# Moving VectorE's side work into the gap between a unit's product and its remainder, in a four-layer conditional kernel

## The chip, the cores and the metric

The kernel runs on one core of a Trainium2 chip. The metric is the device time of one execution in microseconds (us), the median of three runs. TensorE does the matmuls, ScalarE activations and copies, VectorE and GpSimd elementwise work; SyncE issues all DMAs. In the profile they are PE (PEld is its weight load), ACT, DVE, POOL and SP.

## The reference, cut to what matters

Four layers, each added to its input; x is 128 batches of 32 tokens of 128 features, cond is 128x8, all float32.

```
dense_w = top-2 softmax weights of cond, normalised              # per batch
x = x + sum_e dense_w[:,e] * mlp(x, skill_e) + mlp(x, shared)    # mlp: (gelu(x@gate) * (x@up)) @ down, inner 512
x = x + x@W_base.T + b + 2 * sum_e cond[:,e] * (x @ As_e.T) @ Bs_e.T
x = x + x @ (sum_g cond[:,g] * weight_g * mask).T + bias
x = x + mlp3(x, expert argmax(cond))                             # silu, inner 256, with biases
```

## The kernel before, in words

Float32 products are made of two halves: a rounded part ("hi") and a remainder ("lo", the value minus its hi), and three matmuls hi·hi, hi·lo, lo·hi (`split_product`, line 1196 in the profile whatever it computes). Weights and activations are split on the chip.

**Shared stage.** 32 units, one for each group of 512 tokens (8) and quarter of the inner width (4). A unit is: gate and up on TensorE (six matmuls), `gelu` on ScalarE (L560), `mul` on VectorE (L886, the product, in PSUM), `hi` on ScalarE (L566), `lo` on VectorE (L890), down on TensorE (three matmuls). Each engine has its own program, in order; semaphores join them. TensorE does gate and up of unit n+2 (up waits for lo of unit n) and then down of unit n. VectorE also adds a finished group (`shared_result`, L895), between mul and lo at units 6, 10, ... 30. After lo, VectorE runs the routing, a few small dependent instructions at most units from 3 to 19 (`route_...`; `step` waits for each instruction's own end), and the slot tables at units 27 and 30. Meanwhile ScalarE rounds the eight experts' weights in halves of 768 columns (`expert_hi`, L573) at units 3 to 25, GpSimd subtracts in four parts of 384 columns (L444), and SyncE writes hi and lo of each expert to a scratch in HBM (L345, 1.5 MB) and loads the raw weights of a later one (L341, 0.75 MB) into one of three buffers. A new expert can be rounded only when the write of the one three before has landed.

**Between the stages.** TensorE waits for the tables, issues 22 dummy matmuls (`keep_busy`, L1203) and three small ones, and then waits for tile 0's tokens and weights. SyncE waits until all experts are written and then reads the expert of tile 0 (L368).

**Routed stage.** 28 tiles of 12 slots (384 columns), four units each, with the same chain: gelu L580, mul L901, hi L585, lo L905. At a tile's third unit VectorE writes the result of the tile before (L911) between mul and lo. GpSimd copies the next tile's rows (L458) and adds results to the residual (L468). For tiles 1 to 15 VectorE calls `prepare(first + c)` after lo in each unit: one instruction or two that prepare a later layer: mask and three bfloat16 parts of layer 2's weights in halves (`w2_...`, L997 to L1009), small sums of cond, layer 1's weights, and remainders of layer 3's weights (L977) in every second unit from tile 8. `late_step` waits for the instruction's own end. These tiles are written out; the other twelve run in a loop of two. SyncE, in its loop over tiles t, reads tile t's expert (1.5 MB, three buffers, waiting for tile t-3 to be done), issues layer 3's raw weights at tiles 4 to 11, writes the parts of layer 2's weights to HBM at 7 to 9 and reads them back stacked at 11 to 16. The first use of the stack is after the last tile.

Then come layers 1 to 3 and the output (from 300.8 us), whose code the change does not touch.

Of the kernel before, what the change touches and what calls it, by code (L numbers as in the profile page):

```python
# [23 lines left out]
ALU = mybir.AluOpType  # L24
# [68 lines left out]
PREP_FIRST, PREPARED = 1, 16  # L93

W3_FIRST = 8
# [28 lines left out]
def build(nc, consts_d, cond_d, xt_d, w0_d, w1_d, cond_er_d, b1_d, w2_d, mask_d, condt_d, b2_d, w3_d, b3_d, out_d):  # L124
# [3 lines left out]
    with ExitStack() as ctx:  # L128
# [193 lines left out]
        def _(sp):  # L322
# [12 lines left out]
            def stage_expert(e):  # L335
                buf = (e + 1) % STAGES
                if e == 2:
                    sp.wait_ge(ws_lo, 2)
                if e >= STAGES:
                    sp.wait_ge(wx_lo, 4 * (e - STAGES + 1))  # L340
                sp.dma_start(stage[:, buf, :], w0_d[e]).then_inc(ld_w[buf], 16)  # L341

            def write_expert(e):
                sp.wait_ge(wx_lo, 4 * (e + 1))
# [83 lines left out]
        def _(pool):  # L428
# [108 lines left out]
        def _(act):  # L537
# [30 lines left out]
            def expert_hi(e, half):  # L568
# [4 lines left out]
                ins = act.copy(wx[:, e % BUFS, 0, half * W0 // 2:(half + 1) * W0 // 2],  # L573
                               stage[:, buf, half * W0 // 2:(half + 1) * W0 // 2])
                if half == 1:
                    ins.then_inc(wx_hi, 1)
# [12 lines left out]
            for n in range(VS):  # L589
# [139 lines left out]
        def _(dve):  # L729
# [184 lines left out]
            for n in range(VS):  # L914
# [3 lines left out]
                lo(n, n % 2)  # L918
# [16 lines left out]
                if n == 27: route_tables()  # L935
                if n == 30: route_gathered_weights()
# [54 lines left out]
            def of_half(half):  # L991
                return slice(half * E // 2, (half + 1) * E // 2)

            def w2_masked(half):
                dve.wait_ge(ld_late, late_inputs)
                h = of_half(half)
                late_step(dve.tensor_tensor(w2raw[:, h, :], w2raw[:, h, :], mask[:, None, :].to_broadcast([P, E // 2, F]), ALU.mult))  # L997

            def w2_part(k, half):
                h = of_half(half)  # L1000
                ins = dve.tensor_copy(w2p[:, k, h, :], w2raw[:, h, :])
                if k == 2 and half == 1:
# [4 lines left out]
            def w2_rest(k, half):  # L1007
                h = of_half(half)
# [20 lines left out]
            def prepare(i):  # L1029
# [4 lines left out]
                elif i < 6: w2_masked(i - 4)  # L1034
                elif i < 16:
                    k, what, half = (i - 6) // 4, (i - 6) // 2 % 2, i % 2
                    if what == 0: w2_part(k, half)
                    else: w2_rest(k, half)
                elif i == 16: y_part(0)
                elif i == 17: y_rest(0)  # L1040
                elif i == 18: y_part(1)
                elif i == 19: y_rest(1)
                elif i == 20: y_part(2)
                elif i == 21: y_first()
                elif i == 22: y_second()
                elif i == 23: y_third()
                elif i == 24: er_part()
                elif i == 25: w1_hi()
                elif i == 26: w1_rest()
                else:  # L1050
                    n = i - 4 * (W3_FIRST - PREP_FIRST)
                    if n >= 0 and n % 2: w3_lo_part(n // 4, n // 2 % 2)
# [462 lines left out]
```

## Time and profile before

| what | us |
|---|---|
| median of three runs (lowest, highest) | 422.12 (421.76, 422.15) |
| profiled execution, its own time | 421.34 |
| its span, first to last instruction | 419.5 |
| shared stage, from unit 3's steps to the end of TensorE's matmuls | 21.4 to 94.9 |
| first matmul of a routed tile | 102.26 |
| last routed mul starts | 300.82 |

An engine's busy time says little by itself here: all stages are chains through three engines. The rows below give stretches, waits and single instructions; a start time is counted from the span's begin.

### The profile page before, as it was taken

To read this page: it belongs to the slowest core of one execution; us is meant where nothing else is said; L and a number is where in the kernel's file an instruction comes from. 1 tells how busy PE (TensorE), PEld (TensorE's weight loads), DVE (VectorE), ACT (ScalarE), POOL (GpSimd) and SP (SyncE) were. 2 spreads that over 40 slices of the span, in tenths; PEclk is the share of its full clock that TensorE was granted. 3 is DMA by queue.
4 is the path that set the end of the run, shared out by engine and by line. 5 is a ranking of instruction groups with operands and counts; after the bars stand their busy time and mean duration, and the time that the engine had idled before them with its cause. 6 is when DMAs were issued, how large, how long until landed. Compare 5 with 4: busy or idle time off the path is not lost.

```text
span 419.5 us, 9418 instructions
## 1 busy us (share of the span) xinstructions
PE 378.7 (90%) x2289; PEld 319.5 (76%) x2289; DVE 300.0 (72%) x603; ACT 243.9 (58%) x591; POOL 242.2 (58%) x917
## 2 busy tenths in 40 slices
PE   6788886998998899999999999999989997999955
PEld 3566554774977778888888999999847775999955
DVE  3687778672777777777777677677686774888853
ACT  5655654751443444566555555555675656999952
POOL 1563464434267647677676776867448522488960
PEclk9889999999999999999999999999989998999996
DMA  7907897557575599799896576674061053698805
GB/s 267 368 8 265 252 360 244 224 226 309 198 279 195 199 302 288 284 307 214 314 204 252 205 285 212 238 286 166 2 243 46 2 227 156 271 368 356 360 0 200
DMA packets 17763, 96.27 MB, mean 229 GB/s; under 512 B 5186, under 2 KB 5738, under 8 KB 12906
## 3 DMA queue, kind: packets, MB, share of 16 engines
q1 hardware_dynamic: 17738, 95.98, 63.4%
q8 instruction: 10, 0.16, 0.2%
q14 instruction: 15, 0.12, 0.1%
HBM read 62.36 MB, written 15.47 MB: 186 GB/s over the span
## 4 chain that ended last, share of the span: by engine, by line
DVE 35%; ACT 18%; PE 17%; issue 16%; POOL 6%; POOLq 3%; DMA 1%; DVEq 1%; SPq 1%; ACTq 0%
DVE ps L901 14%; PE ps L1196 11%; ACT hidden_hi L585 11%; POOL residual L526 5%; DVE ps L886 4%; ACT hidden_hi L566 3%; DVE hidden_lo L905 3%; DVE hidden_lo L890 3%; ACT gelu_out L580 2%; DVE w_hi_lo L977 2%; PE ps L1372 2%; PE ps L1466 1%; ACT w_bot L649 1%; POOLq L518 1%; DMA b<-in_b_layer 1%
## 5 line engine op out<-in xcount | busy, mean ns | idle before, releaser
L1196 PE MATMUL ps<-tile_x,expert_weights 128*128 128x384 f32 x672 | 148.5, 345 | 10.2 <-DVE hidden_lo L905 8.0
L1196 PEld LDWEIGHTS ps<-tile_x,expert_weights 128*128 128x128 f32 x672 | 114.0, 188 | 28.2 <-DVE hidden_lo L905 23.5
L468 POOL TENSOR_TENSOR residual<-residual,tile_out 128x32 f32 x336 | 76.3, 269 | 61.7 <-DVE tile_out L911 61.7
L585 ACT CAST hidden_hi<-ps 128x384 fp32r<-128x384 f32 x112 | 53.9, 481 | 94.3 <-DVE ps L901 92.7
L905 DVE TENSOR_TENSOR hidden_lo<-ps,hidden_hi 128x384 fp32r<-128x384 f32 x112 | 62.4, 557 | 48.5 <-ACT hidden_hi L585 46.1
L1196 PE MATMUL ps<-hidden_hi,expert_weights 128*128 128x384 f32 x224 | 75.6, 338 | 1.0 <-DVE hidden_lo L905 1.0
L458 POOL CAST tile_x<-x_hi_lo 128x64 fp32r x336 | 63.4, 244 | 18.1 <-issue 17.8
L901 DVE TENSOR_TENSOR ps<-gelu_out,ps 128x384 f32<-128x384 f32 x112 | 62.3, 556 | 8.3 <-PE ps L1196 6.5
L1196 PE MATMUL ps<-x_hi_lo,shared_weights 128*128 (+1 forms) x192 | 56.3, 421 | 13.0 <-DVE hidden_lo L890 10.6
L580 ACT ACTIVATE gelu_out<-ps 128x384 f32<-128x384 f32 x112 | 55.7, 497 | 6.6 <-PE ps L1196 6.6
L1196 PEld LDWEIGHTS ps<-x_hi_lo,shared_weights 128*128 128x128 f32 x192 | 36.4, 196 | 27.5 <-DVE hidden_lo L890 16.3
L526 POOL TENSOR_TENSOR residual<-residual,tile_out 128x32 f32 x168 | 39.5, 272 | 18.5 <-ACT tile_out L696 13.1
L444 POOL TENSOR_TENSOR expert_weights<-weight_stage,expert_weights 128x384 fp32r<-128x384 f32 x32 | 31.9, 1030 | 30.7 <-ACT expert_weights L573 30.7
L1196 PEld LDWEIGHTS ps<-hidden_hi,expert_weights 128*128 128x128 f32 x224 | 42.1, 188 | 1.7 <-DVE hidden_lo L905 1.7
L1196 PE MATMUL ps<-tile_x,tile_weights 128*128 128x256 f32 x276 | 38.3, 290 | 2.3 <-issue 2.1
L566 ACT CAST hidden_hi<-ps 128x512 fp32r<-128x512 f32 x32 | 18.8, 587 | 34.1 <-DVE ps L886 31.6
L1196 PEld LDWEIGHTS ps<-tile_x,tile_weights 128*128 128x128 f32 x276 | 35.5, 196 | 3.2 <-issue 3.1
L1196 PE MATMUL ps<-hidden_lo,expert_weights 128*128 128x384 f32 x112 | 37.7, 337 | 0.0
L890 DVE TENSOR_TENSOR hidden_lo<-ps,hidden_hi 128x512 fp32r<-128x512 f32 x32 | 22.1, 691 | 16.8 <-ACT hidden_hi L566 16.3
L1196 PE MATMUL ps<-hidden_hi,shared_weights 128*128 128x512 f32 x64 | 26.1, 408 | 0.0
L886 DVE TENSOR_TENSOR ps<-gelu_out,ps 128x512 f32<-128x512 f32 x32 | 22.1, 690 | 2.2 <-PE ps L1196 1.8
L686 ACT ACTIVATE silu_out<-ps,tile_weights 128x256 f32<-128x256 f32 x46 | 21.8, 479 | 3.0 <-PE ps L1196 2.1
(163 smaller groups left out, 531.8 us busy)
## 6 DMA issues: line engine op xcount, KB each, us to landing
expert_weights<-expert_weights_split SPq DMA_DIRECT2D x28, 1536.0 KB, 6.6
tile_weights<-w_hi_lo SPq DMA_DIRECT2D x23, 770.5 KB, 4.3
expert_weights_split<-expert_weights SPq DMA_DIRECT2D x8, 1536.0 KB, 8.7
weight_stage<-in_w_layer SPq DMA_DIRECT2D x8, 768.0 KB, 5.5
w_hi_lo<-in_w_layer SPq DMA_DIRECT2D x8, 384.0 KB, 7.6
x_raw<-in_x_feature SPq DMA_DIRECT2D x4, 512.0 KB, 6.0
x_slots<-in_x_feature SPq DMA_DIRECT2D x1, 2048.0 KB, 7.7
out<-out_rows SPq DMA_DIRECT2D x8, 256.0 KB, 2.0
```

Source lines behind the costliest of these rows:

```text
L444: pool.tensor_tensor(wx[:, e % BUFS, 1, a:b], stage[:, (e + 1) % STAGES, a:b], wx[:, e % BUFS, 0, a:b].bitcast(F32), ALU.subtract).then_in ...
L458: last = pool.tensor_copy(xs[:, par, :, q, :], xt[:, bass.ds(rows[q], 1), :, :].rearrange("p a k s -> p (a k) s"))
L468: last = pool.tensor_tensor(row, row, zs[:, par, q, :], ALU.add)
L526: last = pool.tensor_tensor(row, row, zs3[:, par, q, :], ALU.add)
L566: act.copy(hh[:, c, :], bank(2 * c + 1)).then_inc(f_hi, 1)
L580: act.activation(gt[:, c, 0:NT], bank(2 * c, NT), ACT.Gelu_apprx_tanh).then_inc(f_gelu, 1)
L585: act.copy(hh[:, c, 0:NT], bank(2 * c + 1, NT)).then_inc(f_hi, 1)
L886: dve.tensor_tensor(bank(2 * c + 1), gt[:, c, :], bank(2 * c + 1), ALU.mult).then_inc(f_mul, 1)
L890: dve.tensor_tensor(hl[:, c, :], bank(2 * c + 1), hh[:, c, :].bitcast(F32), ALU.subtract).then_inc(f_lo, 1)
L901: dve.tensor_tensor(bank(2 * c + 1, NT), gt[:, c, 0:NT], bank(2 * c + 1, NT), ALU.mult).then_inc(f_mul, 1)
L905: dve.tensor_tensor(hl[:, c, 0:NT], bank(2 * c + 1, NT), hh[:, c, 0:NT].bitcast(F32), ALU.subtract).then_inc(f_lo, 1)
L1196: last = pe.matmul(out, w[a], m[b], start=start and n == 0, stop=stop and n == 2)
```

## The change

- VectorE's route steps run between a unit's mul and its lo (lo is moved behind them). The tables go from units 27 and 30 to 22 and 23; TensorE's small matmuls that make them (L1255, L1256) go from ahead of group 6 to ahead of group 5.
- An expert's weights are rounded in thirds of 512 columns at units 3 to 22, and GpSimd subtracts in six parts of 256 columns; each third is signalled. `keep_busy` goes from 22 to 6.
- In the routed tiles, `prepare` runs between mul and lo, in three units of a tile (not the third, which has the result). The work on layer 2's weights is in quarters; the span is tiles 1 to 19 (`PREPARED` 20, written out) and layer 3's weights are rounded from tile 11 on (`W3_FIRST`).
- SyncE writes layer 2's parts at tiles 13 to 15 and reads the stack at 16 to 21; the stack's transfer is written with a row's 8192 elements as one dimension.

```diff
-PREP_FIRST, PREPARED = 1, 16
-W3_FIRST = 8
+PREP_FIRST, PREPARED = 1, 20
+W3_FIRST = 11
...
-                sp.dma_start(wstk[row:row + E * parts, :, :],
-                             w2_split[0:parts, :, 64 * half:64 * half + 64].rearrange("k g o t -> (k g) o t")).then_inc(w2_stack, 16)
+                sp.dma_start(wstk[row:row + E * parts, :, :].rearrange("p o t -> p (o t)"),
+                             w2_split[0:parts, :, 64 * half:64 * half + 64].rearrange("k g o t -> (k g) (o t)")).then_inc(w2_stack, 16)
...
-                if 7 <= t < 10:
-                    split_out(t - 7)
+                if 13 <= t < 16:
+                    split_out(t - 13)
...
-                if 11 <= t < 17:
-                    n = t - 11
+                if 16 <= t < 22:
+                    n = t - 16
                     stack_in(n // 3, 3 - n % 3)
...
             for e in range(E):
-                pool.wait_ge(wx_hi, e + 1)
-                for part in range(4):
-                    a, b = part * W0 // 4, (part + 1) * W0 // 4
+                for part in range(6):
+                    if part % 2 == 0:
+                        pool.wait_ge(wx_hi, 3 * e + part // 2 + 1)
+                    a, b = part * W0 // 6, (part + 1) * W0 // 6
...
-                for half in range(2 * E):
-                    if n == 3 + 3 * half // 2:
-                        expert_hi(half // 2, half % 2)
+                for third in range(3 * E):
+                    if n == 3 + 5 * third // 6:
+                        expert_hi(third // 3, third % 3)
...
                 mul(n, n % 2)
                 if n >= 6 and n % 4 == 2:
                     shared_result((n - 6) // 4)
-                lo(n, n % 2)
+
                 if n == 3: route_counts()
...
-                if n == 27: route_tables()
-                if n == 30: route_gathered_weights()
+                if n == 22: route_tables()
+                if n == 23: route_gathered_weights()
+                lo(n, n % 2)
...
                     if c == 2:
                         routed_result(t - 1, 1 - par)
+                    elif first is not None:
+                        prepare(first + min(c, 2))
                     lo_tile(v, c % 2)
-                    if first is not None:
-                        prepare(first + c)
...
-                tile(t, t % 2, 4 * (t - PREP_FIRST))
+                tile(t, t % 2, 3 * (t - PREP_FIRST))
...
-            keep_busy(22, bank(7), kb[:, 0:P], kb[:, :])
+            keep_busy(6, bank(7), kb[:, 0:P], kb[:, :])
```

## Rows read from the trace of the kernel before

**Rows 1.** Windows: stretch, its length, busy of each engine, PEclk, DMA share, GB/s.

```profile
21.40:73.00 51.60, 41.80 (x160) 29.81 (x158) 41.55 (x82) 28.06 (x48) 25.54 (x25) 0.97 0.67 229
94.90:102.30 7.40, 5.37 (x27) 2.35 (x26) 1.59 (x3) 0.59 (x1) 4.47 (x24) 1.00 0.77 297
110.70:225.20 114.50, 106.27 (x546) 92.25 (x545) 87.83 (x179) 58.78 (x136) 75.37 (x355) 1.00 0.79 255
225.20:300.80 75.60, 75.23 (x420) 71.24 (x418) 54.58 (x107) 41.09 (x94) 53.09 (x268) 1.00 0.56 208
```

**Rows 2.** Waits over the span: us in total, times, longest.

```profile
DVE hidden_lo L905 <- ACT hidden_hi L585: 46.1, 84, 0.6
...
DVE hidden_lo L890 <- ACT hidden_hi L566: 16.3, 25, 0.7
```

**Rows 3.** Timeline, VectorE, unit 8's steps: start, length, instruction.

```profile
36.54 0.29 DVE L815 TENSOR_TENSOR prod<-route_scratch,onehots 128x8 f32<-128x8 f32 x1
36.87 0.93 DVE L816 TENSOR_TENSOR prod<-route_scratch,onehots 128x8 f32<-128x8 f32 x1
37.84 0.94 DVE L817 TENSOR_TENSOR prod<-route_scratch,onehots 128x8 f32<-128x8 f32 x1
38.81 0.70 DVE L886 TENSOR_TENSOR ps<-gelu_out,ps 128x512 f32<-128x512 f32 x1
```

**Rows 4.** Timeline, GpSimd, the expert's remainder beside those steps.

```profile
34.83 3.92 POOL L444 TENSOR_TENSOR expert_weights<-weight_stage,expert_weights 128x384 fp32r<-128x384 f32 x4 [5.25 <-ACT expert_weights L573]
```

**Rows 5.** Page, part 2: GB/s moved in 40 equal slices.

```profile
GB/s 267 368 8 265 252 360 244 224 226 309 198 279 195 199 302 288 284 307 214 314 204 252 205 285 212 238 286 166 2 243 46 2 227 156 271 368 356 360 0 200
```

**Rows 6.** Timeline, all engines, from the last expert to tile 0.

```profile
83.43 0.83 ACT L573 CAST expert_weights<-weight_stage 128x768 fp32r<-128x768 f32 x1
...
84.34 3.94 POOL L444 TENSOR_TENSOR expert_weights<-weight_stage,expert_weights 128x384 fp32r<-128x384 f32 x4 [2.82 <-ACT expert_weights L573]
...
88.30 0.33 SPq L345 DMA_DIRECT2D expert_weights_split<-expert_weights  x1
...
95.25 4.92 PE L1203 MATMUL ps<-constants_bf 128*128 128x512 bf16 x22 [0.34 <-DVE slot_weight L880]
95.52 1.41 SPq L368 DMA_DIRECT2D expert_weights<-expert_weights_split  x3
...
102.26 0.94 PE L1196 MATMUL ps<-tile_x,expert_weights 128*128 128x384 f32 x4 [1.68 <-POOL tile_x L458]
```

**Rows 7.** Timeline, VectorE, a routed unit with a prepared step.

```profile
129.18 0.56 DVE L901 TENSOR_TENSOR ps<-gelu_out,ps 128x384 f32<-128x384 f32 x1
130.29 0.56 DVE L905 TENSOR_TENSOR hidden_lo<-ps,hidden_hi 128x384 fp32r<-128x384 f32 x1 [0.55 <-ACT hidden_hi L585]
130.76 0.68 DVE L1009 TENSOR_TENSOR w_raw<-w_raw,w_parts 128x512 f32<-128x512 f32 x1
131.48 0.56 DVE L901 TENSOR_TENSOR ps<-gelu_out,ps 128x384 f32<-128x384 f32 x1
```

**Rows 8.** Timeline, VectorE, a routed unit without one.

```profile
166.88 0.55 DVE L901 TENSOR_TENSOR ps<-gelu_out,ps 128x384 f32<-128x384 f32 x1
167.98 0.56 DVE L905 TENSOR_TENSOR hidden_lo<-ps,hidden_hi 128x384 fp32r<-128x384 f32 x1 [0.55 <-ACT hidden_hi L585]
168.45 0.55 DVE L901 TENSOR_TENSOR ps<-gelu_out,ps 128x384 f32<-128x384 f32 x1
```

**Rows 9.** Timeline, VectorE: first mul of tile 1 and of tile 20.

```profile
110.69 0.56 DVE L901 TENSOR_TENSOR ps<-gelu_out,ps 128x384 f32<-128x384 f32 x1 [0.25 <-issue]
...
251.08 0.56 DVE L901 TENSOR_TENSOR ps<-gelu_out,ps 128x384 f32<-128x384 f32 x1 [0.17 <-issue]
```

**Rows 10.** Groups by form: busy us, mean ns of one, idle before.

```profile
L1009 DVE TENSOR_TENSOR w_raw<-w_raw,w_parts 128x512 f32<-128x512 f32 x4 | 2.7, 681 | 0.0
...
L977 DVE TENSOR_TENSOR w_hi_lo<-w_hi_lo 128x384 fp32r<-128x384 f32 x16 | 9.3, 580 | 0.0
```

**Rows 11.** DMA from 195 to 245 us, with three reads of the stack.

```profile
DMA packets 1189, 12.82 MB, mean 256 GB/s; under 512 B 164, under 2 KB 164, under 8 KB 164
```

More of the change, by code:

```diff
@@ L566, in hi, with expert_hi @@
                 act.copy(hh[:, c, :], bank(2 * c + 1)).then_inc(f_hi, 1)
-            def expert_hi(e, half):
+            def expert_hi(e, third):
                 buf = (e + 1) % STAGES
@@ L572, in expert_hi @@
                     act.wait_ge(wx_out[e % BUFS], 16 * (e // BUFS))
[L573 to L576, printed above, removed]
+                a, b = third * W0 // 3, (third + 1) * W0 // 3
+                act.copy(wx[:, e % BUFS, 0, a:b], stage[:, buf, a:b]).then_inc(wx_hi, 1)
             def gelu_tile(v, c):
@@ L988, in w1_rest, with of_part, w2_masked, w2_part @@
                 dve.tensor_tensor(w1[:, 1, :], w1raw[:, :], w1[:, 0, :].bitcast(F32), ALU.subtract).then_inc(w1_lo, 1)
-            def of_half(half):
-                return slice(half * E // 2, (half + 1) * E // 2)
-            def w2_masked(half):
+            def of_part(q):
+                return slice(q * E // 4, (q + 1) * E // 4)
+            def w2_masked(q):
                 dve.wait_ge(ld_late, late_inputs)
[L996 to L1000, printed above, removed]
+                h = of_part(q)
+                late_step(dve.tensor_tensor(w2raw[:, h, :], w2raw[:, h, :], mask[:, None, :].to_broadcast([P, E // 4, F]), ALU.mult))
+            def w2_part(k, q):
+                h = of_part(q)
                 ins = dve.tensor_copy(w2p[:, k, h, :], w2raw[:, h, :])
-                if k == 2 and half == 1:
+                if k == 2 and q == 3:
                     ins.then_inc(w2_parts, 3)
@@ L1005, in w2_part, with w2_rest @@
                     late_step(ins)
-            def w2_rest(k, half):
-                h = of_half(half)
+            def w2_rest(k, q):
+                h = of_part(q)
                 late_step(dve.tensor_tensor(w2raw[:, h, :], w2raw[:, h, :], w2p[:, k, h, :], ALU.subtract))
@@ L1033, in prepare @@
                 elif i == 3: bias_columns()
[L1034 to L1052, printed above, removed]
+                elif i < 8: w2_masked(i - 4)
+                elif i < 28:
+                    k, what, q = (i - 8) // 8, (i - 8) // 4 % 2, i % 4
+                    if what == 0: w2_part(k, q)
+                    else: w2_rest(k, q)
+                elif i == 28: y_part(0)
+                elif i == 29: y_rest(0)
+                elif i == 30: y_part(1)
+                elif i == 31: y_rest(1)
+                elif i == 32: y_part(2)
+                elif i == 33: y_first()
+                elif i == 34: y_second()
+                elif i == 35: y_third()
+                elif i == 36: er_part()
+                elif i == 37: w1_hi()
+                elif i == 38: w1_rest()
+                elif i < 39 + 2 * E: w3_lo_part((i - 39) // 2, (i - 39) % 2)
             def tile(t, par, first=None):
@@ L1249, in _ @@
             pe.wait_ge(ws_lo, 2)
-            with pe.Fori(0, NG // 2 - 1) as i:
+            with pe.Fori(0, NG // 2 - 2) as i:
                 shared_group(2 * i, 0)
                 shared_group(2 * i + 1, 1)
+            shared_group(NG - 4, 0)
             pe.wait_ge(sel_done, 3)
@@ L1256, in _ @@
             pe.matmul(ps[:, 6, 0:N0], kc[:, C_ONE:C_ONE + P], selw[:, 0, :], start=True, stop=True).then_inc(slots_done, 1)
+            shared_group(NG - 3, 1)
             shared_group(NG - 2, 0)
```

4 lines of the change are left out of this document (2 added, 2 removed).

## The prediction, made before the changed kernel was run

> **What bounds the kernel now.** I read the windows by stage first, then the waits, then the timeline where the waits point. In the shared stage from 21.4 to 73.0 us TensorE works 41.8 of 51.6 us; from 110.7 to 225.2 it works 106.3 of 114.5, and from 225.2 to 300.8 it works 75.2 of 75.6, at a granted clock of 0.97 to 1.00 throughout [rows 1]. So the last tiles run at TensorE's own pace, and in the two stretches that hold VectorE's side work something else sets it. The waits say what: VectorE stands 46.1 us, 84 times, ahead of the routed lo and 16.3 us, 25 times, ahead of the shared lo, each time until ScalarE's hi is done [rows 2]. That is 0.55 and 0.65 us a unit in which VectorE has nothing to do, while its side work comes later, behind lo, where it holds up the next mul. One unit shows it. Its mul starts at 129.18, its lo at 130.29, the prepared step at 130.76, the next mul at 131.48: 2.30 us [rows 7]. Without a prepared step the same chain takes 168.45 - 166.88 = 1.57 us [rows 8]. TensorE needs about that: the 75.6 us from tile 16 on are 12 tiles of four units, 1.575 us each [rows 1]. The two paces are balanced, so a step taken off the chain is time won, down to this floor.
>
> **Prepared steps of the routed tiles (term C).** Without a step lo starts 1.10 us after mul [rows 8], because hi ends then; the next instruction behind a mul or a lo can start 0.47 us after it (168.45 - 167.98). A prepared step placed there starts at 0.47 and has until 1.10: 0.63 us. What goes there? The 512-column subtraction took 0.681 us and would not fit; it is now 256 columns. The trace shows no 256-column one: half of 0.681 is 0.34, the 384-column step took 0.580 [rows 10], and I take 0.43, with 0.58 as the upper end. Layer 3's remainders keep 384 columns, 0.580: 0.47 + 0.58 = 1.05, still ahead of 1.10. A third unit, where the result sits in the gap, gets no step. So each prepared unit should take 1.57 to 1.58 us. From tile 1's first mul to tile 20's there are 251.08 - 110.69 = 140.4 us [rows 9]; in the new kernel these 19 tiles are 76 units of 1.58, 120.1 us. **C = -20.3**; the four tiles that leave VectorE's loop are in this. The cover is thin, 0.05 us: a step that is 0.1 us later puts 0.1 us on lo, and on TensorE's next up behind it. With 0.1 on all 55 steps C is -15; the other end is TensorE's 1.56, -21. Could the quarters cost more than they hide? There are twelve instructions more; if none were hidden, at 0.43 against 0.681 for half as many, about 2 us.
>
> Moved with it: the writes of layer 2's parts and the reads of the stack go six and five tiles later on SyncE's queue, behind the expert of their tile. The parts are ready at prepare's step 27, tile 10's first unit; SyncE comes to tile 13's write only after tile 10 is done, so its wait adds nothing. The stack is used after tile 27, and its last read goes at 21: six tiles of 6.3 us. Nobody else waits for either. Expert reads, 1.57 MB a tile, now come every 6.3 us, 250 GB/s; with layer 3's 0.39 MB at tiles 4 to 11 it is 312 GB/s, below the 371 that a slice reached [rows 5]. ScalarE's rounding for layer 3 moves three tiles later and keeps its lead of two tiles or more on VectorE.
>
> **Route steps of the shared stage (term A).** Eighteen units carry steps; at 6, 10, 14 and 22 the added group already fills the gap. Fourteen gaps of 0.65 us [rows 2] are 9.1 us, if each step stretch is as long. The floor is TensorE's idle time there, 51.6 - 41.8 = 9.8 us [rows 1]. Against it stands the lock-step of VectorE and GpSimd [rows 3, 4]. Unit 8 has three products of 128x8 values; the first takes 0.29 us, the next two 0.93 and 0.94. They end at 37.80 and 38.78, and GpSimd's four parts of 0.98 us, started at 34.83, end at 37.77 and 38.75: each step stood until a part of GpSimd was over. The new parts have 256 columns, by proportion 0.65 us, and I take 0.70, so a held step loses 0.3 us less. But GpSimd does the same work in a shorter stage: busy 25.5 of 51.6 us now [rows 1], it will be busy some two thirds of the time, so more steps meet it. I let the two cancel: **A = -9**. Bounds: -12, the floor with 2 us won behind 73.0 and from shorter holds; -1, if one half of the 43 route steps (counted in the code) is held 0.4 us longer than now, 8 us. The tables at unit 22 add to a unit whose gap is full what they no longer add at 27.
>
> The Trainium skill, page "SBUF — State Buffer", section "Who interferes with whom", has the rule: VectorE and GpSimd share one port pair under an exclusive lock, and a VectorE instruction with two SBUF inputs and a GpSimd instruction that reads SBUF shut each other out until the one that began is done. The 0.93 and 0.94 agree. By this rule the steps gain less than the gap offers, since lo, which every unit needs, now stands behind a held step; its case is the first rival. By the rule alone, with that half held, the sum below would be about 8 us smaller.
>
> **Between the stages (term B).** From 94.9 to 102.26 TensorE spends 7.4 us: 0.34 waiting, 4.92 in 22 dummy matmuls, 1.68 idle ahead of tile 0's first matmul, the rest in three small ones [rows 6]. Sixteen dummies fewer are 16/22 of 4.92, 3.6 us. The 1.68 are put down to GpSimd's copies, but the expert's read was issued at 95.52 and I hold it to be the one that came last. Does it come earlier? Now ScalarE starts the last half at 83.43 (unit 25), GpSimd ends its four parts at 88.28, the write goes at 88.30, the read at 95.52, tile 0 starts at 102.26: 18.8 us [rows 6]. In the new kernel the last third is at unit 22, three units or 6.3 us earlier in the stage; behind it come 0.6 us of copy and two parts of 0.7 instead of 4.85, so 16.0 us. In the old scale the weights are there at 77.1 + 16.0 = 93.1, and TensorE wants them at 94.9 + 2.1 = 97.0: 3.9 us to spare, and the 1.68 go too. **B = -5.2**. Its cover is the DMA: an expert costs a load and a write, 2.36 MB, every 2.5 units of some 2.3 us, 410 GB/s, above the best slice of 371 [rows 5]; at 371 it takes 6.4 instead of 5.75 us, and five experts fall 3.2 us behind. That fits the 3.9, barely. If ScalarE must stand for a buffer, all behind it on ScalarE, gelu and hi, stands too: B's other end is 0.
>
> **The sum.** 421.34 (the profiled execution, 1.84 over its span of 419.5) - 9.0 - 5.2 - 20.3 = 386.8. The median of the runs, 422.12, is 0.78 above the profiled one, so I say 388.
>
> **The stack in one run a row** I cost at nothing. From 195 to 245 us the DMA queues carried 1189 packets, 164 of them under 512 B, and three of the six reads of the stack are in it [rows 11]. Runs of 256 B (one output row of 128 bfloat16) would be 3072 packets for those 768 KB. They are long already; this edit changes the text of a transfer that the queue cuts the same way.
>
> **Rivals.** (1) The lock and the DMA eat the shared gain: A = -1 and B = -4, with C as forecast: 422.1 - 25.3 = 397. For it: two of three steps held [rows 3], and the 410 GB/s. Against: holds are a third shorter. (2) The prepared steps are late by 0.1 us each, C = -15: 393. For it: 0.05 us of cover. Against: the 384-column step took 0.580 beside GpSimd and the mul of the same width 0.55 to 0.56 [rows 10, 8], so GpSimd's short instructions of this stage hardly hold it. (3) All goes down to TensorE's floor: A = -12, B = -6, C = -21, 383. (4) Slower: the new form of the stack's transfer is served by one of 16 DMA engines. Its 1.5 MB at 371/16 = 23 GB/s take 67 us, and the expert reads of those six tiles need 4.2 us each on that engine, 25 more: 92 us where the six tiles take 38. That is 54 us lost against 34.5 won, 441 us; on two engines it is 33 + 25 - 38 = 20, and the kernel is still faster, so it decides only at one engine. Against it: the runs exist now [rows 11], and TensorE does not idle there.
>
> **Chances.** Forecast 0.53; rival 1 0.20; rival 2 0.10; rival 3 0.11; both 1 and 2 (402) 0.02; rival 4 0.03; gains that cancel to under 0.2% 0.01. A change of 0.2%, 0.8 us, is about what a measurement of this kernel can tell. Faster: 0.96, same 0.01, slower 0.03. The range goes from 381, past rival 3, to 401, past rival 1; the forecast's own is 384 to 392.
>
> **What the new profile would show.** C right: mul to mul 1.57 to 1.60 us in tiles 1 to 19, the wait of lo for hi gone where a step stands, TensorE's wait for lo near zero. A right: TensorE's last matmul ahead of the dummies ends near 86 us instead of 94.9; wrong if steps of 0.7 us end with GpSimd's parts in most units and lo starts over 1.4 us behind mul. B right: first routed matmul at about 88 us, six dummies ahead of it, under 0.5 us of idle; wrong if ScalarE waits for the write of an expert or TensorE stands at tile 0. The forecast as a whole is wrong above all if the lock holds steps twice as often as I allow, or if TensorE, now without pauses, is granted a lower clock than the 1.00 that its last 75.6 us had [rows 1].

## The result, and the profile after

The changed kernel took 389.72 us (median of four runs, 388.3 to 390.61), the kernel before on the same chip 421.94 (421.56 to 422.15): a ratio of 0.9235, 95% interval 0.9211 to 0.926. The forecast was 388. The profiled execution took 390.61 us with a span of 388.8; before it was 421.34 and 419.5, so 30.7 us went where the sum had 34.5. Medians and ranges here and below take in all runs of a kernel, while the ratios leave out the few that lie over 1.5% above its fastest.

Line numbers have moved: in the new kernel the shared mul, hi and lo are L885, L567, L889, the routed ones L900, L584, L904, the matmuls L1194, the dummies L1201. The windows of the new kernel (stretch, length, busy of PE, PEld, DVE, ACT and POOL, granted clock, DMA share, GB/s), to be read against [rows 1]:

```profile
19.20:62.50 43.30, 38.48 (x154) 27.71 (x152) 40.48 (x82) 30.19 (x57) 32.77 (x44) 1.00 0.77 310
86.00:89.00 3.00, 2.93 (x16) 1.65 (x16) 1.30 (x2) 0.61 (x2) 0.00 (x0) 1.00 1.03 438
96.20:171.00 74.80, 74.67 (x419) 71.13 (x418) 63.02 (x140) 41.43 (x95) 56.84 (x274) 1.00 0.77 279
171.00:217.00 46.00, 45.98 (x261) 44.42 (x260) 43.49 (x88) 30.57 (x71) 39.38 (x171) 1.00 0.94 281
217.00:228.00 11.00, 8.25 (x46) 7.72 (x45) 5.88 (x13) 4.57 (x10) 7.23 (x38) 1.00 0.92 257
228.00:271.00 43.00, 42.91 (x245) 41.58 (x244) 31.32 (x61) 23.59 (x54) 28.41 (x144) 1.00 0.52 193
```

TensorE now works without a pause from 96.2 us to 217 and from 228 to 271. Between them, from 217 to 228, it works 8.25 of 11 us: a hole that the kernel before did not have. The waits over the whole span (us, times, longest), against [rows 2]:

```profile
DVE hidden_lo L904 <- ACT hidden_hi L584: 27.6, 67, 0.7
...
DVE hidden_lo L889 <- ACT hidden_hi L567: 9.0, 16, 0.7
```

Part of both gaps is filled: 46.1 us became 27.6, and 16.3 became 9.0. The landmarks, each the start of a mul in the two timelines, say where the time was won:

| stretch | won, us | forecast |
|---|---|---|
| up to unit 31's mul (95.11 before, 85.91 after) | 9.2 | 9.0 (A) |
| from there to tile 0's first mul (103.67, 89.57) | 4.9 | 5.2 (B) |
| tile 0 (to 110.69, 96.25) | 0.3 | 0 |
| tiles 1 to 19 (to 251.08, 220.44) | 16.2 | 20.3 (C) |
| tiles 20 to 27 and the rest | 0.1 | 0 |

Of the 9.2 us, 0.85 was there before any moved step had run: unit 3's mul starts at 19.40 before and at 18.55 now. From 14.8 to 20.5 us the granted clock was 0.70 in the profile before and 1.00 in the new one, so this part belongs to two executions and not to the change. Two kernels below with the same shared stage and the slow start (all 22 dummies, and the prepared steps behind lo; unit 3 at 19.41) have unit 31's mul at 86.76 and 86.73. Like with like, A won 8.4 us.

**The boundary.** Timeline of the new kernel from the last shared matmuls to tile 0, against [rows 6]:

```profile
86.34 0.98 PEld L1201 LDWEIGHTS ps<-constants_bf 128*128 128x128 bf16 x6 [0.27 <-issue]
86.57 1.24 PE L1201 MATMUL ps<-constants_bf 128*128 128x512 bf16 x5
...
87.97 0.25 PE L1325 MATMUL ps<-constants,b_rows 40*128 40x40 f32 x1
88.15 1.00 PEld L1194 LDWEIGHTS ps<-tile_x,expert_weights 128*128 128x128 f32 x6
88.15 1.31 PE L1194 MATMUL ps<-tile_x,expert_weights 128*128 128x384 f32 x6
```

Six weight loads of dummies (one matmul record is missing), three small matmuls, and tile 0 starts without idle time ahead of it: the 1.68 us are gone. Its expert's read was issued at 78.04 and took 6.9 us, so it was there 3.2 us before it was wanted.

**The route steps.** Timeline of VectorE in the unit with the three products, against [rows 3], and GpSimd's parts beside them, against [rows 4]:

```profile
31.17 0.69 DVE L885 TENSOR_TENSOR ps<-gelu_out,ps 128x512 f32<-128x512 f32 x1
31.76 0.16 DVE L814 TENSOR_TENSOR prod<-route_scratch,onehots 128x8 f32<-128x8 f32 x1
31.96 0.66 DVE L815 TENSOR_TENSOR prod<-route_scratch,onehots 128x8 f32<-128x8 f32 x1
32.65 0.67 DVE L816 TENSOR_TENSOR prod<-route_scratch,onehots 128x8 f32<-128x8 f32 x1
33.35 0.69 DVE L889 TENSOR_TENSOR hidden_lo<-ps,hidden_hi 128x512 fp32r<-128x512 f32 x1
```
```profile
24.90 8.39 POOL L445 TENSOR_TENSOR expert_weights<-weight_stage,expert_weights 128x256 fp32r<-128x256 f32 x12
```

Twelve parts in 8.39 us are 0.70 each, as the working had it (all 48 have a mean of 0.749). The held products take 0.66 and 0.67 instead of 0.93 and 0.94. They still push lo: it starts 2.18 us behind mul here, where unit 31, without steps, has 1.35 (85.91 to 87.26). Over the stage, the 45 route and table instructions took 19.1 us before and 20.1 now; 13 of them were longer than 0.5 us, now 19 are, but the long ones are shorter (0.73 us in the mean, from 0.88). In 16 of the 32 units lo starts over 1.4 us behind mul, and these delays come to 11.6 us. So some 8.5 of the 20.1 us lie hidden beside hi, about what A won like with like.

**The routed units.** Two neighbouring instructions tell the first loss. Timeline of VectorE, a prepared unit of tile 4 in the new kernel, against [rows 7, 8]:

```profile
115.56 0.55 DVE L900 TENSOR_TENSOR ps<-gelu_out,ps 128x384 f32<-128x384 f32 x1
116.02 0.29 DVE L1001 CAST w_parts<-w_raw 128x256 bf16<-128x256 f32 x1
...
116.72 0.56 DVE L904 TENSOR_TENSOR hidden_lo<-ps,hidden_hi 128x384 fp32r<-128x384 f32 x1 [0.42 <-ACT hidden_hi L584]
117.20 0.55 DVE L900 TENSOR_TENSOR ps<-gelu_out,ps 128x384 f32<-128x384 f32 x1
```

The step is over at 116.31, 0.41 us before lo starts. ScalarE's hi runs from 116.14 for 0.48, to 116.62. Yet lo starts 1.16 us behind mul and the unit takes 1.64, not 1.57. Of the 76 units from tile 1 to tile 19, 31 take 1.64 or 1.65, and 43 take 1.57 to 1.59. The 31 have a step with `late_step`, whose wait for the step's own end stands ahead of lo; the units with layer 3's remainders, 0.55 to 0.69 us long but without that wait, are among the 43. So are the seven other units whose last step has no such wait.

The remaining two are one unit of 1.99 in tile 6 and the second loss, tile 19's last unit of 3.52 us. TensorE's timeline there, then SyncE's queue, then the DMA of the 6 us behind tile 20's read (the last number of an issue is us to landing):

```profile
216.89 0.34 PE L1194 MATMUL ps<-hidden_hi,expert_weights 128*128 128x384 f32 x1
218.98 1.31 PE L1194 MATMUL ps<-tile_x,expert_weights 128*128 128x384 f32 x6 [1.75 <-DMA expert_weights<-expert_weights_split]
```
```profile
208.03 0.33 SPq L368 DMA_DIRECT2D expert_weights<-expert_weights_split  x1
208.41 0.43 SPq L378 DMA_DIRECT2D w_stack<-layer_weight_parts  x1
```
```profile
DMA packets 128, 1.42 MB, mean 237 GB/s; under 512 B 17, under 2 KB 17, under 8 KB 17
...
expert_weights<-expert_weights_split SPq DMA_DIRECT2D x1, 1536.0 KB, 10.7
```

The read of tile 20's expert goes out at 208.03 and is wanted at about 217.1, so it has 9 us; it took 10.7. From 96 to 180 us the same reads took 6.7 in the median, from 180 to 230, beside the stack's reads, 9.1. Tile 21's came late too, with a unit of 2.49.

The account of C: 76 units at 1.575 are 119.7 us; 31 units with 0.069 each add 2.1, the unit of 1.99 adds 0.4, the stand 1.9: 124.2, and the timeline has 124.19. The cause of the 1.99 stays open: there too lo comes late (1.51 us behind mul) behind a step of 0.40 with a wait, but the unit takes 1.64 in the kernel with the route steps behind lo, where that wait stands as well.

### The profile page after: what moved, and what is told of

Read it like the earlier page. It is cut to its first block, busy times and chain, and to the rows that moved or that the text cites. A ratio compares the mean times of both kernels' runs of the same rounds, so it can differ in the third digit from the quotient of the medians.

```text
span 388.8 us, 9405 instructions
## 1 busy us (share of the span) xinstructions
PE 360.3 (93%) x2271; PEld 315.7 (81%) x2273; DVE 300.8 (77%) x615; ACT 244.8 (63%) x599; POOL 247.5 (64%) x933
## 4 chain that ended last, share of the span: by engine, by line
PE 43%; DVE 19%; issue 12%; ACT 10%; POOL 6%; DMA 4%; POOLq 3%; SPq 1%; DVEq 1%; ACTq 0%
PE ps L1194 36%; DVE ps L900 7%; POOL residual L527 6%; ACT hidden_hi L584 5%; DVE ps L885 3%; DMA expert_weights<-expert_weights_split 3%; PE ps L1372 2%; PE ps L1466 2%; ACT w_bot L648 2%; DVE hidden_lo L904 1%; POOLq L519 1%; DMA b<-in_b_layer 1%; ACT hidden_hi L567 1%; POOLq L527 1%; PE ps L1201 1%
## 5 line engine op out<-in xcount | busy, mean ns | idle before, releaser
L1194 PE MATMUL ps<-tile_x,expert_weights 128*128 128x384 f32 x672 | 138.0, 340 | 2.9 <-DMA expert_weights<-expert_weights_split 2.7
L1194 PEld LDWEIGHTS ps<-tile_x,expert_weights 128*128 128x128 f32 x672 | 115.2, 188 | 9.8 <-issue 3.4
L584 ACT CAST hidden_hi<-ps 128x384 fp32r<-128x384 f32 x112 | 53.8, 481 | 75.7 <-DVE ps L900 74.1
L904 DVE TENSOR_TENSOR hidden_lo<-ps,hidden_hi 128x384 fp32r<-128x384 f32 x112 | 62.5, 558 | 30.4 <-ACT hidden_hi L584 27.6
L459 POOL CAST tile_x<-x_hi_lo 128x64 fp32r x336 | 65.8, 249 | 21.7 <-issue 21.2
L1194 PE MATMUL ps<-hidden_hi,expert_weights 128*128 128x384 f32 x224 | 75.4, 337 | 1.0 <-DVE hidden_lo L904 1.0
L900 DVE TENSOR_TENSOR ps<-gelu_out,ps 128x384 f32<-128x384 f32 x112 | 62.1, 555 | 4.6 <-ACT gelu_out L579 3.5
L1194 PE MATMUL ps<-x_hi_lo,shared_weights 128*128 128x512 f32 (+1 forms) x192 | 53.9, 408 | 7.8 <-DVE hidden_lo L889 5.4
L1194 PEld LDWEIGHTS ps<-x_hi_lo,shared_weights 128*128 128x128 f32 x192 | 35.0, 188 | 21.2 <-DVE hidden_lo L889 10.4
L1194 PEld LDWEIGHTS ps<-hidden_hi,expert_weights 128*128 128x128 f32 x224 | 42.0, 188 | 1.7 <-DVE hidden_lo L904 1.7
L445 POOL TENSOR_TENSOR expert_weights<-weight_stage,expert_weights 128x256 fp32r<-128x256 f32 x48 | 34.3, 749 | 11.6 <-ACT expert_weights L575 11.6
L1194 PE MATMUL ps<-tile_x,tile_weights 128*128 128x256 f32 x276 | 36.7, 282 | 2.9 <-issue 1.8
L1194 PE MATMUL ps<-hidden_lo,expert_weights 128*128 128x384 f32 x112 | 37.6, 336 | 0.0
L1194 PEld LDWEIGHTS ps<-tile_x,tile_weights 128*128 128x128 f32 x276 | 34.0, 188 | 3.6 <-issue 3.6
L567 ACT CAST hidden_hi<-ps 128x512 fp32r<-128x512 f32 x32 | 18.8, 588 | 24.5 <-DVE ps L885 24.4
L889 DVE TENSOR_TENSOR hidden_lo<-ps,hidden_hi 128x512 fp32r<-128x512 f32 x32 | 22.1, 690 | 9.5 <-ACT hidden_hi L567 9.0
L1194 PE MATMUL ps<-hidden_hi,shared_weights 128*128 128x512 f32 x64 | 25.2, 394 | 0.0
L1144 DVE TENSOR_TENSOR hidden_lo<-ps,hidden_hi 128x512 fp32r<-128x512 f32 x23 | 15.9, 692 | 8.5 <-ACT hidden_hi L690 8.5
```

The lines of the kernel that those rows point to most:

```text
L445: pool.tensor_tensor(wx[:, e % BUFS, 1, a:b], stage[:, (e + 1) % STAGES, a:b], wx[:, e % BUFS, 0, a:b].bitcast(F32), ALU.subtract).then_in ...
L459: last = pool.tensor_copy(xs[:, par, :, q, :], xt[:, bass.ds(rows[q], 1), :, :].rearrange("p a k s -> p (a k) s"))
L567: act.copy(hh[:, c, :], bank(2 * c + 1)).then_inc(f_hi, 1)
L584: act.copy(hh[:, c, 0:NT], bank(2 * c + 1, NT)).then_inc(f_hi, 1)
L889: dve.tensor_tensor(hl[:, c, :], bank(2 * c + 1), hh[:, c, :].bitcast(F32), ALU.subtract).then_inc(f_lo, 1)
L900: dve.tensor_tensor(bank(2 * c + 1, NT), gt[:, c, 0:NT], bank(2 * c + 1, NT), ALU.mult).then_inc(f_mul, 1)
```

## The experiments

Three theories for the 4.1 us missing in C were put against each other: the wait ahead of lo (W); the stack's reads, which make expert reads late (S); and, as a rival to both, the lock of VectorE and GpSimd or the new form of the transfer. A and B were tested by undoing them. Each kernel is the changed one with the edit shown. "Won" and "lost" are against the changed kernel's first profile unless another is named.

### The changed kernel again

> The changed kernel unaltered, as the mark for the next three on the same chip. Expected: 388 to 391 us, with TensorE standing 2 to 3 us in all at the first matmuls of tiles 20 and 21 until an expert's read lands.

394.54 us (389.01 to 397.58), ratio 0.931 [0.9255, 0.9364]. 388 to 391 was expected: the profiled run (389.12 us) lies in it, the median does not. The profile shows the stand at tile 19's end once more, a unit of 3.06 us with 1.64 of waiting (2 to 3 was expected), and the last mul at 269.71. So runs of one kernel lie several us apart, and differences of 3 us are read from stretches of the profiles, not from medians.

### The wait ahead of the next step

```diff
             def late_step(ins, now=False):
...
                 ins.then_inc(late, 1)
-                dve.wait_ge(late, lates[0])
+                if now:
+                    dve.wait_ge(late, lates[0])
...
             def prepare(i):
+                if 0 < i < 39:
+                    dve.wait_ge(late, lates[0])
```

> A prepared step's wait for its own end is moved from right behind it (where lo carries it together with its wait for ScalarE's hi) to ahead of the next prepared step, one unit later. Theory W (the second wait on lo costs the 0.065 us by which prepared units take 1.64 and not 1.575 us): some 33 units at 1.575 us, 2.1 us faster than the changed kernel, about 387.5 us. Rival L (the port lock or the step's length makes those units longer): no change, 1.64 us stays.

388.08 us (386.02 to 390.13), ratio 0.9194 [0.9161, 0.9228]. VectorE's timeline, a unit of tile 3, to be read against the one above:

```profile
115.96 0.55 DVE L900 TENSOR_TENSOR ps<-gelu_out,ps 128x384 f32<-128x384 f32 x1
116.42 0.40 DVE L1002 CAST w_parts<-w_raw 128x256 bf16<-128x256 f32 x1
117.06 0.56 DVE L904 TENSOR_TENSOR hidden_lo<-ps,hidden_hi 128x384 fp32r<-128x384 f32 x1 [0.24 <-ACT hidden_hi L584]
117.53 0.55 DVE L900 TENSOR_TENSOR ps<-gelu_out,ps 128x384 f32<-128x384 f32 x1
```

The step is longer, 0.40, and ends nearer to lo, and still lo starts 1.10 us behind mul: the unit takes 1.57. All 75 units of tiles 1 to 19 but the last take 1.57 or 1.58. Tile 1 to tile 20 took 121.14 us against 124.19; 0.43 of the 3.05 is a shorter stand (3.09), the rest is the 31 units and the one of 1.99. W holds for the 31 units. That VectorE's step was too long, or held by GpSimd, falls: the step was over in both.

### The stack after the last expert

```diff
-                if 16 <= t < 22:
-                    n = t - 16
-                    stack_in(n // 3, 3 - n % 3)
+            for n in range(6):
+                stack_in(n // 3, 3 - n % 3)
             for done, count in ((er_done, 1), (w1_lo, 1)):
```

> The six reads of layer 2's stack are issued behind the last tile's expert read instead of at tiles 16 to 21. Theory S (the stack's reads delay the expert reads queued behind them): the stand at tiles 20 and 21 goes, 2.5 to 3.5 us faster than the changed kernel, 386 to 387 us. Rival (the stand is a late consequence of tiles that simply come faster than the experts can be read): same time, the stand stays at tile 20 or later. A third outcome: the reads now end too late for their first use after tile 27, and the time is longer by the wait there.

392.79 us (391.4 to 393.52), ratio 0.9308 [0.9283, 0.9332]. The stand at tile 20 is gone, no unit behind tile 6 is over 2 us and the last mul is at 267.98, 3.0 us earlier: S holds for the stand. But the time is not better. SyncE's queue and TensorE at the stack's first use, then the same use in the changed kernel:

```profile
252.49 2.43 SPq L378 DMA_DIRECT2D w_stack<-layer_weight_parts  x6
```
```profile
272.87 9.32 PE L1359 MATMUL ps<-cond_stack,w_stack 48*128 48x128 bf16 x104 [2.38 <-DMA w_stack<-layer_weight_parts]
```
```profile
273.46 7.58 PE L1360 MATMUL ps<-cond_stack,w_stack 48*128 48x128 bf16 x104
```

Six reads of 1.5 MB in all, issued from 252.49 to 254.92, hold TensorE until 272.87: some 18 us behind the last issue, with one expert read ahead of them. TensorE stood 2.38 us for them, and then the 104 matmuls of its row took 9.32 us where the changed kernel's took 7.58, at a granted clock of 0.63 and not 1.00. So the third outcome came, and its price is 2.4 us of waiting and 1.7 us in slower matmuls, more than the 3.0 us that were won.

### The stack's transfer in its old form

```diff
-  wstk[row:row + E * parts, :, :].rearrange("p o t -> p (o t)"), ... .rearrange("k g o t -> (k g) (o t)")
+  wstk[row:row + E * parts, :, :],                               ... .rearrange("k g o t -> (k g) o t")
```

> The stack's transfer is written as in the kernel before (rows, 64 outputs, 128 inputs), all else as in the changed kernel. Theory (the queue cuts both forms the same way): same time within 0.3 us, the same count of packets. Rival (the old form moves 256 B runs): some 6000 packets more and a longer stand at tiles 17 to 21, 2 us slower or more.

388.84 us (388.16 to 390.74), ratio 0.9217 [0.9193, 0.9242]. The page's DMA line of this kernel, the same as of the changed one to the last digit:

```profile
DMA packets 17765, 96.30 MB, mean 248 GB/s; under 512 B 5186, under 2 KB 5738, under 8 KB 12906
```

The packets are the same, as forecast, and the stand is there too (3.74 us at tile 19's end). The medians cannot show that the times agree within 0.3 us, but the 2 us of the rival and its 6000 packets did not come.

### The route steps behind lo

```diff
                     shared_result((n - 6) // 4)
+                lo(n, n % 2)
                 if n == 3: route_counts()
...
                 if n == 23: route_gathered_weights()
-                lo(n, n % 2)
```

> The changed kernel with the route steps and tables of the shared stage behind lo again; thirds, six parts, units of the tables and the routed tiles as changed. Theory A (the gap between mul and lo hides up to 0.65 us a unit): 8 to 10 us slower than the changed kernel, 398 to 400 us, unit 31's mul near 94 us. Rival (the gain of the stage is from shorter holds by GpSimd and the finer grain of the experts): under 3 us slower.

397.54 us (395.18 to 402.55), ratio 0.9404 [0.9339, 0.9469]. Unit 31's mul comes at 93.95, 8.0 us later. Its unit 3 starts at 18.58, like the changed kernel's, so of the 8.4 us that A won like with like, 8.0 belong to the place of the steps, and about 0.3 to the rest of the edit, measured with the steps behind lo (thirds, 256-column parts, earlier tables). In this profile tile 20's expert is in time, and the last mul is only 4.9 us late; why the stand was absent is not known.

### The prepared steps behind lo

```diff
-                    elif first is not None:
-                        prepare(first + min(c, 2))
                     lo_tile(v, c % 2)
+                    if first is not None and c != 2:
+                        prepare(first + min(c, 2))
```

> The changed kernel with the prepared steps of tiles 1 to 19 behind lo again, still three a tile and in quarters. Theory C (a step behind lo adds its length to the unit): some 55 steps of 0.3 to 0.55 us, 20 to 24 us slower than the changed kernel less the 2 to 3 us of the stand at tile 20 that slower tiles give back: 407 to 412 us. Rival (most of the stage's gain comes from other things, such as quarters or the expert reads): under 10 us slower.

407.54 us (407.26 to 408.03), ratio 0.9641 [0.9623, 0.9659]. Tile 1 to tile 20 takes 142.98 us instead of 124.19: 18.8 us from the place alone, even though the stand is absent here (an expert read has 7.5 us a tile). That is also 2.6 us more than the 140.39 of the kernel before, which had halves and not quarters behind lo: the smaller pieces cost more in sum, about the 2 us that the working allowed for, and have to be hidden to pay.

### All 22 dummies

```diff
-            keep_busy(6, bank(7), kb[:, 0:P], kb[:, :])
+            keep_busy(22, bank(7), kb[:, 0:P], kb[:, :])
```

> The changed kernel with 22 instead of 6 dummy matmuls ahead of tile 0. Theory B (TensorE itself sets the start of tile 0): 16 of 0.22 us, 3.6 us slower, 393 us. Rival (tile 0's weights come last and the dummies lie under that wait): 0 to 1 us slower.

395.62 us (392.54 to 396.16), ratio 0.9367 [0.935, 0.9383]. TensorE's timeline (one record of 22 is missing):

```profile
87.42 4.70 PE L1201 MATMUL ps<-constants_bf 128*128 128x512 bf16 x21
...
92.45 1.31 PE L1194 MATMUL ps<-tile_x,expert_weights 128*128 128x384 f32 x6
```

From unit 31's mul to tile 1's first it lost 4.30 - 0.85 = 3.45 us; 3.6 were reckoned for 16 dummies. The rest of B, 1.4 us, is about the wait for tile 0's operands, which the kernel before had (1.68) and neither of these two has.

### GpSimd's parts of 512 columns

```diff
-                for part in range(6):
-                    if part % 2 == 0:
-                        pool.wait_ge(wx_hi, 3 * e + part // 2 + 1)
-                    a, b = part * W0 // 6, (part + 1) * W0 // 6
+                for part in range(3):
+                    pool.wait_ge(wx_hi, 3 * e + part + 1)
+                    a, b = part * W0 // 3, (part + 1) * W0 // 3
...
-                                       ALU.subtract).then_inc(wx_lo, 1)
+                                       ALU.subtract).then_inc(wx_lo, 2)
```

> The changed kernel with GpSimd's remainders of an expert in three parts of 512 columns (1.28 us each) instead of six of 256 (0.70 us). Theory (a route step with both inputs in SBUF stands until GpSimd's instruction is over): some 15 steps are held 0.3 to 0.6 us longer, 4 to 8 us slower in the shared stage. Rival (the length of a part does not matter; GpSimd's sum falls from 34 to 31 us): 0 to 1 us faster.

393.38 us (391.53 to 395.67), ratio 0.9317 [0.9269, 0.9364]. GpSimd's group, then the three products in VectorE's timeline:

```profile
L444 POOL TENSOR_TENSOR expert_weights<-weight_stage,expert_weights 128x512 fp32r<-128x512 f32 x24 | 30.9, 1307 | 17.8 <-ACT expert_weights L574 17.8
```
```profile
34.00 1.16 DVE L813 TENSOR_TENSOR prod<-route_scratch,onehots 128x8 f32<-128x8 f32 x1
35.19 0.17 DVE L814 TENSOR_TENSOR prod<-route_scratch,onehots 128x8 f32<-128x8 f32 x1
35.40 0.17 DVE L815 TENSOR_TENSOR prod<-route_scratch,onehots 128x8 f32<-128x8 f32 x1
```

GpSimd's work is less in sum (30.9 us instead of 34.3), its parts are longer (1.307 us instead of 0.749), and a held product now takes 1.16. Unit 20's mul is at 66.2 instead of 62.5, and unit 31's at 89.61, 3.7 us late. 0.86 of the 3.7 was there at unit 3 already (19.41 against 18.55). So holds are paid by the length of GpSimd's part. Parts of 512 columns cost some 3 us against parts of 256; the 4 to 8 us expected were too much. The rule of the Trainium skill (page "SBUF — State Buffer", section "Who interferes with whom") says that the blocked instruction waits for the whole of the other one; 1.16 and 0.66 agree with it.

### The stack's reads two tiles apart

```diff
-                if 16 <= t < 22:
-                    n = t - 16
+                if 16 <= t < 28 and t % 2 == 0:
+                    n = (t - 16) // 2
```

> The six reads of the stack are issued at every second tile from 16 to 26 and not at every tile from 16 to 21; nothing else differs. Theory S (the stand of TensorE before tile 20's first unit, 3.52 us where a unit takes 1.58, and the 2.49 us at tile 21, come from stack reads issued so close together that expert reads behind them land late): the expert reads have two tiles for each stack read, no unit of the second stage is longer than 2.0 us on account of an expert, tile 20's first multiply lies 1.9 us earlier than in the changed kernel's profile (218.5) and the last one 2.8 us earlier (268.2). Rival (each stack read makes the one expert read behind it late, however far apart they are): one or more units of 2.5 to 3.5 us remain, at tiles 20 to 28, and the last multiply stays within 1 us of 271.0.

389.79 us (387.38 to 391.18), ratio 0.9229 [0.9203, 0.9254]. Tile 19's last unit takes 2.34 us instead of 3.52 and tile 21's is normal; the last mul is at 268.81, 2.2 us earlier. Neither theory had that: spreading takes most of the stand, and one expert read behind a stack read is still 0.9 us late.

### The same bytes in rows of 4 KB

```diff
-                sp.dma_start(wstk[row:row + E * parts, :, :]..., w2_split[0:parts, :, 64 * half:64 * half + 64]...)
+                for a in range(0, 64, 16):
+                    sp.dma_start(wstk[row:row + E * parts, a:a + 16, :]..., w2_split[0:parts, :, 64 * half + a:64 * half + a + 16]...)
...
-            pe.wait_ge(w2_stack, 16 * 2 * 3)
+            pe.wait_ge(w2_stack, 16 * 2 * 3 * 4)
```

> Each stack read is issued as four transfers of 4 KB a row and not as one of 16 KB a row, at the same places; the bytes are the same. Theory P (the expert reads are late because the stack's long rows, 16 to 48 of 16 KB in one read, hold the few DMA engines that carry them): shorter rows spread better, no unit longer than 2.0 us at tiles 19 to 21, last multiply 2.8 us earlier than 271.0. Rival (the bytes in the queue ahead of the expert read are what counts, in whatever rows): units of 2.5 to 3.5 us at tiles 19 to 21 stay, last multiply within 1 us of 271.0.

389.82 us (387.98 to 392.53), ratio 0.9241 [0.9211, 0.9272]. In its profile TensorE does not wait for an expert in the second stage. TensorE's timeline at tile 20, and the DMA from 208 to 214 us, which answers to the view of the changed kernel above:

```profile
216.69 0.34 PE L1195 MATMUL ps<-hidden_hi,expert_weights 128*128 128x384 f32 x1
217.15 1.30 PE L1195 MATMUL ps<-tile_x,expert_weights 128*128 128x384 f32 x6
```
```profile
DMA packets 257, 1.89 MB, mean 315 GB/s; under 512 B 51, under 2 KB 51, under 8 KB 129
...
expert_weights<-expert_weights_split SPq DMA_DIRECT2D x1, 1536.0 KB, 9.2
```

The same bytes are ordered at the same places, and 1.89 MB move in the 6 us instead of 1.42; tile 20's read takes 9.2 us instead of 10.7 and is just in time. The last mul is at 268.29, 2.7 us earlier, as theory P had it. But these 6 us are the place where the changed kernel had fallen behind. Windows over the whole stretch of the stack: the changed kernel, this one, and the kernel with the stack behind the last expert, which reads no stack here:

```profile
183.00:217.00 34.00, 33.98 (x194) 33.01 (x192) 32.49 (x65) 22.70 (x53) 30.16 (x130) 1.00 0.95 276
183.00:217.00 34.00, 34.00 (x195) 33.43 (x193) 32.50 (x65) 22.84 (x53) 30.18 (x130) 1.00 0.97 281
183.00:217.00 34.00, 34.00 (x196) 33.99 (x195) 32.48 (x65) 22.72 (x53) 30.23 (x130) 1.00 0.71 251
```

The stack's reads raise the DMA share from 0.71 to 0.95 for 25 GB/s more, and 4-KB rows change that little (0.97 for 30). So the stack's bytes keep the DMA engines busy far longer than an expert's, in either row length; short rows at most shift when the expert beside them lands. That they cured the stand is not shown: it is one profile, the median cannot show 2.7 us, and the kernel with the route steps behind lo, with 16-KB rows, had no stand either. That each read writes only 16 to 48 rows is a rival that no run changed.

### The wait ahead and the reads apart, and the changed kernel beside them

Both edits shown above (the wait ahead of the next step, the reads two tiles apart), on the same chip as the changed kernel.

> Both edits together: the wait for the previous step stands ahead of the next step and not on the remainder, and the stack reads lie two tiles apart. If the two costs are separate, they add: 3.05 us (the first edit's own measured gain between tile 1 and tile 20) and 2.8 us less than the changed kernel in the second stage, a last multiply near 265.2, and some 5.9 us off the time, 1.4 per cent of the kernel before: 383.5 to 385.5 us, ratio 0.910 to 0.914. If the expert reads then bound the stage (they have less time per tile), the stands come back at other tiles and the time stays at the 388 us of the first edit alone.

> The changed kernel, on this chip beside the three others: 389 to 391 us, ratio 0.922 to 0.926, with a stand of 2.5 to 3.5 us at one of the tiles 19 to 21.

Together: 386.27 us (383.42 to 390.24), ratio 0.9136 [0.9107, 0.9165]. The changed kernel beside it: 391.7 (388.59 to 394.1), ratio 0.9261 [0.9224, 0.9299]; the intervals do not touch. Tile 1's first mul and tile 20's, in VectorE's timeline of the version with both edits, against [rows 9]:

```profile
96.33 0.55 DVE L900 TENSOR_TENSOR ps<-gelu_out,ps 128x384 f32<-128x384 f32 x1
...
216.34 0.56 DVE L900 TENSOR_TENSOR ps<-gelu_out,ps 128x384 f32<-128x384 f32 x1 [0.26 <-PE ps L1197]
```

That is 120.01 us, where the forecast for the changed kernel had 120.1. The last mul is at 265.42, 5.6 us earlier (5.8 expected); the median is 0.8 us above the 383.5 to 385.5 that were expected. This is the fastest version of the study. The changed kernel's own median is 0.7 us above what was expected of it, and its third profile has the longest stand of all, 5.05 us; what follows it is told at the end.

## Why the prediction was right, and where it was off

- **What bounds the kernel, and the direction**: right. Side work between product and remainder lies beside ScalarE's hi, and the chain behind it shortens by what it no longer carries; undoing the two moves alone gave back 8.0 and 18.8 us. The nearness of 388 to 389.72 is in part luck: in the profiles the terms came out 3.8 us smaller than the sum had them, and the runs of the changed kernel above had a median of 394.54, inside the range but outside the forecast's own 384 to 392.
- **A, -9**: measured -9.2, of which 0.85 is the clock of the profile before, so -8.4. The step "I let the two cancel" nearly held: more steps were held, each for less, and their sum grew by 1.0 us. The sign "lo starts over 1.4 us behind mul" came in half of the units, so the lock does push lo, as rival 1 has it, but by far less than its -1 needs; parts of 512 columns cost about 3 us more.
- **B, -5.2**: measured -4.9, 3.45 of it the dummies by the experiment. The cover for the last expert, estimated at 3.9 us and measured at 3.2, was enough, at 310 GB/s and a DMA share of 0.77 from 19.2 to 62.5 us. ScalarE stood for an expert's write once, 0.6 us.
- **C, -20.3**: measured -16.2. This term was mis-sized, at two steps. The first is "0.47 + 0.58 = 1.05, still ahead of 1.10. So each prepared unit should take 1.57 to 1.58 us." The steps did end in time, but the text weighed only their length, and its cover of 0.05 us was misread: remainders of up to 0.69 us end at 1.15 and lo still starts at 1.10, just as a step starts 0.46 us behind a mul of 0.55. It did not count the wait that `late_step` leaves between the step and lo: 31 units of 0.07, 2.1 us, or about 2.6 with the unit of 1.99. Rival 2 had the kind of loss (0.1 us on a unit), with the wrong cause and on all 55 steps.
- The second step is "Nobody else waits for either", with its "312 GB/s, below the 371 that a slice reached". The expert reads stand in the same queues as the stack's reads, and TensorE waits for them. The comparison took the wrong limit. In the stretch of the stack 281 GB/s went with a DMA share of 0.94, so the engines were full far below 371; the stack's bytes cost them more time than others, as the windows with and without them show. [rows 1] could have warned: 255 GB/s at a share of 0.79 would be 323 at a full one (an estimate), hardly above the 312 that were needed. It cost 1.9 us inside C, and 0.9 at tile 21 behind it.
- **The stack's form at nothing**: right; the same packets, and not slower. Rival 4 (one DMA engine, 441 us) did not come.
- **The clock**: 1.00 in the profiled run's stretches from 19.2 us to the last mul, so the condition named for a wrong forecast did not arise there. The profile before had less in its first units, and so did other runs (below).

## What to carry to other kernels

Work put into a gap must bring no wait into it: place the wait for its result ahead of the instruction that uses the result, not ahead of the next one in the program. When a stage gets faster, recompute every transfer that shares its queues, by DMA busy share and by the time from issue to need, not by the best GB/s of another stretch, since bytes of different transfers can cost the engines different time. Where VectorE and GpSimd hold each other, the length of one instruction is the price, so cut the longer engine's work into shorter ones. Compare two profiles from a point before the change first acts: a clock that differed at the start is not a gain.

## What the runs showed that was not expected

**A wait for something long done still cost 0.07 us.** In the changed kernel lo followed a step that ended 0.41 us earlier, and started 0.10 us after hi's end (116.62 to 116.72); without the wait between, it started 0.04 after it (117.02 to 117.06). That two waits in a row cause it is inferred from the code; what is shown is that moving the one removes it.

**The stack's bytes were slow, alone too.** 1.5 MB of the stack in 16-KB rows, 48 rows at most in a read, had all landed only some 18 us after the last of its reads was issued, with one expert read ahead of them; from 258 to 263 us of that kernel a full DMA share (1.11 by the window) went with 128 GB/s. 4-KB rows let the expert read beside them land 1.5 us sooner at one tile, but took the same share over the stretch. Which engines carried the rows is not shown.

**After an idle stretch TensorE ran at its lower clock, sometimes.** Windows of the changed kernel's third run around its stand at tile 20, and of the kernel with the wait moved, in the first units:

```profile
219.70:222.60 2.90, 2.90 (x9) 2.90 (x10) 0.56 (x1) 0.49 (x1) 1.44 (x9) 0.52 1.00 355
```
```profile
14.80:20.50 5.70, 5.70 (x14) 4.44 (x15) 2.63 (x5) 3.46 (x7) 2.87 (x3) 0.50 0.93 362
```

After 2.91 us of idle ahead of tile 20's first matmul the granted clock was 0.52, nearly all at the 1.2 GHz level; a 384-column matmul took 0.52 us instead of 0.33, and the next unit 2.35 instead of 1.57. After 1.75 us of idle, in the first profile, it stayed at 1.00; after the 2.38 us ahead of the stack's first use it was 0.63 over the next 104 matmuls. In the first units, with idle pieces of 0.65 to 1.22 us in both kernels, the clock fell to 0.50 in one execution and not in the other, and unit 3 came 1.8 us later. So part of the spread of 388 to 395 us is the clock, and part the length of the stand (3.06 to 5.05 us in three profiles). Why one execution is granted less than the next stays open.
